# Cross-attention's value product as three fp32r passes, and two shared groups of a routed feed-forward layer in float32

### What is the reference?

```python
x = x + xattn(layernorm(x), ctx)                 # x: 2 x 1024 x 256, ctx: 2 x 77 x 256, float32
x = x + ffn(layernorm(x))

def xattn(x, context):                           # 8 heads of 64
    q, k, v = heads(x @ Wq), heads(context @ Wk), heads(context @ Wv)
    attn = softmax(q k^T * 64 ** -0.5, axis=-1)
    return concat_heads(attn v) @ Wo + bo

def ffn(x):                                      # 16 experts, 2 for each token, hidden 128; shared hidden 512
    scores, inds = top_k(softmax(x @ Wg.T), 2)
    scores = scores / sum(scores)
    h = silu(x @ We_gate[e].T) * (x @ We_up[e].T)
    y = sum over the two chosen e of scores[e] * (h @ We_down[e].T)
    shared = silu(x @ Ws_gate.T) * (x @ Ws_up.T) @ Ws_down.T
    return y + sigmoid(x @ Wsg.T) * shared
```

### What was edited?

- The turned probabilities are kept as a high part (fp32r, rounded by ScalarE in one copy of 640 columns) and a low part (VectorE's new subtraction `pt_rest` from PSUM). The folded values are split likewise (`vo_high_out` on ScalarE, `vo_rest` on GpSimd): those of the first context ahead of the loop, those of the second in steps 6 and 7, behind the shared weights. TensorE attends in three passes of five fp32r matmuls.
- VectorE's order in a step changes: the residual and the transposed tile's low part come ahead of the shift, and the maxima come at the end of the step before. A small negation moves from VectorE to GpSimd.
- The second to last shared group's down product is float32 too, as the last one was, without the split of its input.
- The first gathered results are loaded and added in two parts of two tiles instead of one of four.

```diff
@@ -64,6 +64,8 @@
     NG = T // SG
     NG_FIRST = 5
     SLICES_AHEAD = 2
+    NG_SPLIT = NG - 2
+    RESULT_PARTS = (0, 2), (2, 2), (4, 4), (8, 4), (12, 4)
...
+            early_sb("unused_too", [P, E * EW - 2 * B * KC * D - KD * 2 * SHID - SJ * D - B * KD * HM - D - KC * P])
+            pt_low = early_sb("pt_low", [P, KC, P], F32R)
+            with ExitStack() as first:
+                vt_all = first.enter_context(nc.sbuf_tensor("vt_all", [P, PAIRS * B * KC * P], F32))
+            vo_parts = early_sb("vo_parts", [P, B, 2, KC, D], F32R)
...
-        pt_sb = sb("pt_sb", [P, KC, P])
+        pt_high = sb("pt_high", [P, KC, P], F32R)
...
+        VO_PARTS = (0, 4), (4, 5)
+        SPLITS = [(0, 1)] + [(n,) for n in range(2, len(ws_slices))]
+        SPLIT_STEPS = len(SPLITS)
...
-            for q in range(T // G4):
+            for q, (t, size) in enumerate(RESULT_PARTS):
                 for c, buf in enumerate((first, second)):
-                    sp.dma_start(buf[:, q * G4:(q + 1) * G4, :],
+                    sp.dma_start(buf[:, t:t + size, :],
                                  results_dram[c * T * P:(c + 1) * T * P, :].rearrange("(p t) d -> p t d", p=P)[
-                                     :, q * G4:(q + 1) * G4, :]).then_inc(results_in[q][c], 16)
+                                     :, t:t + size, :]).then_inc(results_in[q][c], 16)
...
+            def vo_rest(b, part):
+                c0, c1 = VO_PARTS[part]
+                pool.wait_ge(S["vo_high_set"], b * len(VO_PARTS) + part + 1)
+                pool.tensor_tensor(vo_parts[0:KEYS[c1 - 1], b, LOW, c0:c1, :], vo_sb[0:KEYS[c1 - 1], b, c0:c1, :],
+                                   vo_parts[0:KEYS[c1 - 1], b, HIGH, c0:c1, :].bitcast(F32), ALU.subtract).then_inc(S["vo_split"], 1)
+
             xt_rest(0)
             xt_rest(1)
             rstd_first(0, 0, G4)
             xt_rest(2)
             normalize(0, 0)
+            vo_rest(0, 0)
+            vo_rest(0, 1)
             rstd_first(1, G4, 2 * G4)
             xt_rest(3)
             normalize(1, 1)
...
+                if SPLIT_STEPS <= t < SPLIT_STEPS + 2:
+                    vo_rest(1, t - SPLIT_STEPS)
...
             def attend(t):
-                pe.wait_ge(S["pt_set"], t + 1)
+                pe.wait_ge(S["pt_high_set"], t + 1)
                 if t >= 1:
                     pe.wait_ge(S["x2_set"], t)
-                for c in range(KC):
-                    if t == RANKS_AT and c == 2:
-                        pe.wait_ge(S["consts_set"], 1)
-                        pe.wait_ge(S["shifted"], T)
-                        ranks(0, quad[:, 1, 1, 0:R8 * E])
-                    last = mm(result_x, pt_sb[0:KEYS[c], c, :], vo_sb[0:KEYS[c], t // TB, c, :],
-                              start=(c == 0), stop=(c == KC - 1))
+                if t % TB == 0:
+                    pe.wait_ge(S["vo_split"], (t // TB + 1) * len(VO_PARTS))
+                for a, b in PASSES:
+                    if a == LOW:
+                        pe.wait_ge(S["pt_set"], t + 1)
+                    for c in range(KC):
+                        if t == RANKS_AT and (a, b, c) == (HIGH, LOW, 2):
+                            pe.wait_ge(S["consts_set"], 1)
+                            pe.wait_ge(S["shifted"], T)
+                            ranks(0, quad[:, 1, 1, 0:R8 * E])
+                        last = mm(result_x, (pt_high, pt_low)[a][0:KEYS[c], c, :], vo_parts[0:KEYS[c], t // TB, b, c, :],
+                                  start=(c == 0 and (a, b) == PASSES[0]), stop=(c == KC - 1 and (a, b) == PASSES[-1]))
                 last.then_inc(S["attn_in_ps"], 1)
...
-            def shared_out_last():
+            def shared_out_float32(g):
                 pe.wait_ge(S["wso_in"], 16)
-                pe.wait_ge(S["hp_set"], NG * SJ)
+                pe.wait_ge(S["hp_set"], (g + 1) * SJ)
                 for t in range(SG):
-                    n = (NG - 1) * SG + t
+                    n = g * SG + t
+                    if n < T - SG:
+                        pe.wait_ge(S["shared_added"], n - 1)
                     for j in range(SJ):
-                        last = mm(out_bank(n)[:, 0:D], hp_last[:, j, t * P:(t + 1) * P], wso_raw[:, j, :],
+                        last = mm(out_bank(n)[:, 0:D], hp_float32[:, (g - NG_SPLIT) * SJ + j, t * P:(t + 1) * P], wso_raw[:, j, :],
                                   start=(j == 0), stop=(j == SJ - 1))
                     last.then_inc(S["down_in_ps"], 1)
...
                 shared_in(g)
-                shared_out(g - 1)
-            shared_out_last()
+                if g - 1 < NG_SPLIT:
+                    shared_out(g - 1)
+                else:
+                    shared_out_float32(g - 1)
+            shared_out_float32(NG - 1)
...
+            def vo_high_out(b, part):
+                c0, c1 = VO_PARTS[part]
+                act.wait_ge(S["bo_set"], b + 1)
+                act.wait_ge(S["vo_set"], b * (KC - 1) + c1 - 1)
+                act.wait_ge(S["vo_in_ps"], (b + 1) * KC)
+                copy(vo_parts[0:KEYS[c1 - 1], b, HIGH, c0:c1, :], vo_sb[0:KEYS[c1 - 1], b, c0:c1, :]).then_inc(S["vo_high_set"], 1)
...
+            vo_high_out(0, 0)
+            vo_high_out(0, 1)
...
             def pt_out(t):
                 act.wait_ge(S["pt_in_ps"], t + 1)
-                copy(pt_sb[:, 0:KC - 1, :].rearrange("p c k -> p (c k)"), turned[:, 0, :])
-                copy(pt_sb[0:KEYS[-1], KC - 1, :], turned[0:KEYS[-1], 1, 0:P]).then_inc(S["pt_set"], 1)
+                if t >= 1:
+                    act.wait_ge(S["attn_in_ps"], t)
+                copy(pt_high[:, :, :].rearrange("p c k -> p (c k)"), turned_flat[:, 0:KC * P]).then_inc(S["pt_high_set"], 1)
...
+                if n == 3:
+                    act.wait_ge(S["attn_in_ps"], T)
...
+                if SPLIT_STEPS <= t < SPLIT_STEPS + 2:
+                    vo_high_out(1, t - SPLIT_STEPS)
...
-            n_last = (NG - 1) * SJ
+            n_last = NG_SPLIT * SJ
...
+            def pt_rest(t):
+                dve.wait_ge(S["pt_high_set"], t + 1)
+                v.tensor_tensor(pt_low[:, :, :].rearrange("p c k -> p (c k)"), turned_flat[:, 0:KC * P],
+                                pt_high[:, :, :].rearrange("p c k -> p (c k)").bitcast(F32), ALU.subtract).then_inc(S["pt_set"], 1)
...
@@ -1316,14 +1361,16 @@
             def step(t):
                 softmax = t + 2 < T
                 second = 1 <= t <= T
-                if softmax:
-                    maxima(t + 2)
-                    shift(t + 2)
                 if second:
                     residual(t - 1)
+                if 3 <= t and t != RANKS_AT:
+                    x2t_rest(t - 3)
+                if softmax:
+                    shift(t + 2)
+                if t < T:
+                    pt_rest(t)
                 if t == RANKS_AT:
                     choose_second(0)
-                if 3 <= t:
                     x2t_rest(t - 3)
                 if t == RANKS_AT - 2:
                     best(0)
@@ -1342,6 +1389,8 @@
                     invert(t + 2)
                 if t in TURNED_AT:
                     logits_read(TURNED_AT.index(t), result_1)
+                if t + 3 < T:
+                    maxima(t + 3)
                 if t == RANKS_AT:
                     count_before(0)
                     add_regions(0, quad[:, 1, 1, 0:R8 * E])
@@ -1360,13 +1409,13 @@
                 v.tensor_tensor(hp[:, n % 2, :], sg[:, n % 2, :], shared_bank(n)[:, ST:2 * ST],
                                 ALU.mult).then_inc(S["hp_set"], 1)
 
-            def hs_product_last(j):
-                n = (NG - 1) * SJ + j
+            def hs_product_float32(n):
                 dve.wait_ge(S["silu_set"], n + 1)
-                if j == 0:
+                if n == NG_SPLIT * SJ:
                     dve.wait_ge(S["xst_in_ps"], ET)
                     dve.wait_ge(S["kept"], ET)
-                v.tensor_tensor(hp_last[:, j, :], sg[:, n % 2, :], shared_bank(n)[:, ST:2 * ST], ALU.mult).then_inc(S["hp_set"], 1)
+                v.tensor_tensor(hp_float32[:, n - NG_SPLIT * SJ, :], sg[:, n % 2, :], shared_bank(n)[:, ST:2 * ST],
+                                ALU.mult).then_inc(S["hp_set"], 1)
 
             def hs_rest(n):
                 g, j = n // SJ, n % SJ
@@ -1385,6 +1434,7 @@
                 v.scalar_tensor_tensor(x_all[:, t, :], out_bank(t)[:, 0:D], sgate[:, t:t + 1],
                                        x_all[:, t, :], ALU.mult, ALU.add).then_inc(S["shared_added"], 1)
 
+            maxima(2)
             for t in range(T + 1):
                 step(t)
 
@@ -1530,17 +1580,19 @@
                     eh_rest(t + 2)
 
             def add_first(q):
-                group = slice(q * G4, (q + 1) * G4)
-                if q < TG - 1:
-                    dve.wait_ge(S["shared_added"], (q + 1) * G4)
+                t, size = RESULT_PARTS[q]
+                if t + size < T:
+                    dve.wait_ge(S["shared_added"], t + size)
```

(74 more changed lines are left out.)

### What does the profiler show before the change?

How to read it: one execution, slowest core, us unless ns; L and a number is a source line. 1 busy time by engine, 2 the same in 40 slices (tenths; PEclk the granted TensorE clock), 3 DMA queues, 4 the chain that set the end, 5 groups by cost and what they waited for, 6 DMA issues and landing times.

```text
span 252.4 us, 6300 instructions
## 1 busy us (share of the span) xinstructions
PE 243.3 (96%) x1843; PEld 229.4 (91%) x1843; DVE 189.8 (75%) x551; ACT 142.9 (57%) x390; POOL 147.8 (59%) x190
## 2 busy tenths in 40 slices
PE   6999999999999999999999999999999999999974
PEld 6898988997998998879999998999999999999973
DVE  0888788895786599557979489788888788833994
ACT  2735546565555464753456333788888888854200
POOL 8813679887456433777778740577777767770000
PEclk9999999999999999999999999999999999999999
DMA  6999993000000005899366634687776563225983
GB/s 209 373 381 365 336 278 7 0 3 0 0 0 3 1 0 169 281 360 392 119 185 199 194 130 123 173 264 213 199 201 200 175 184 132 87 105 170 377 339 138
DMA packets 31897, 44.57 MB, mean 177 GB/s; under 512 B 7115, under 2 KB 24728, under 8 KB 31608
## 3 DMA queue, kind: packets, MB, share of 16 engines
q1 hardware_dynamic: 23608, 26.77, 35.8%
q0 software_dynamic: 3792, 10.43, 11.0%
q10 hardware_dynamic: 4464, 6.97, 8.6%
HBM read 27.51 MB, written 18.77 MB: 183 GB/s over the span
## 4 chain that ended last, share of the span: by engine, by line
PE 68%; DVE 14%; DMA 5%; POOL 4%; issue 4%; ACT 2%; SPq 0%; DVEq 0%; ACTq 0%; POOLq 0%
PE quad L842 15%; PE result L634 10%; PE quad L764 9%; PE quad L609 8%; PE result L851 6%; PE result L778 5%; PE turned L829 4%; PE turned L621 3%; DMA we_sb<-results 2%; DMA attn_w<-in_wq_t 2%; PE turned L597 2%; POOL tokens_by_expert L517 2%; DVE probs L1194 2%; POOL results L558 2%; PE turned L788 1%
## 5 line engine op out<-in xcount | busy, mean ns | idle before, releaser
L558 POOL DMA_INDIRECT results<-expert_bufs,keep x47 | 49.7, 1057 | 29.4 <-ACT expert_bufs L1091 27.9
L842 PE MATMUL quad<-expert_bufs,rows 128*128 128x128 f32 x376 | 49.7, 275 | 0.2 <-ACT expert_bufs L1072 0.2
L842 PEld LDWEIGHTS quad<-expert_bufs,rows 128*128 128x128 f32 x376 | 46.0, 191 | 0.5 <-ACT expert_bufs L1072 0.5
L764 PE MATMUL quad<-x,wsi_high 128*128 128x256 f32 x224 | 40.9, 284 | 0.0
L517 POOL DMA_INDIRECT tokens_by_expert<-rows,pos x32 | 32.4, 1014 | 10.5 <-issue 7.6
L634 PE MATMUL result<-vo_sb,pt_sb 128*128 128x256 f32 (+1 forms) x160 | 37.9, 382 | 0.2
L764 PEld LDWEIGHTS quad<-x,wsi_high 128*128 128x128 f32 x224 | 34.5, 190 | 0.2
L634 PEld LDWEIGHTS result<-vo_sb,pt_sb 128*128 128x128 f32 (+1 forms) x160 | 29.5, 190 | 4.7 <-issue 0.7
L764 PE MATMUL quad<-x,wsi_low 128*128 128x256 f32 x112 | 31.5, 281 | 0.0
L851 PE MATMUL result<-wd_high,x 128*128 x94 | 28.2, 323 | 0.3 <-DVE x L1510 0.3
L1458 DVE COPY rows<-we_sb 128x512 f32 x47 | 28.0, 599 | 0.1
(11 more groups left out here) (199 smaller groups left out, 587.5 us busy)
## 6 DMA issues: line engine op xcount, KB each, us to landing
expert_bufs<-tokens_by_expert SPq DMA_DIRECT2D x47, 130.0 KB, 2.7
we_sb<-in_w_expert ACTq DMA_DIRECT2D x4, 1024.0 KB, 5.6
tokens_by_expert<-filler SPq DMA_DIRECT2D x1, 3968.0 KB, 23.9
tokens_by_expert<-tokens_by_expert SPq DMA_DIRECT2D x16, 130.0 KB
rows<-in_x_t SPq DMA_DIRECT2D x4, 512.0 KB, 11.0
expert_bufs<-in_w_expert ACTq DMA_DIRECT2D x1, 2048.0 KB, 15.2
rows<-results SPq DMA_DIRECT2D x4, 512.0 KB, 7.4
we_sb<-results SPq DMA_DIRECT2D x4, 512.0 KB, 8.1
```

The lines of the kernel that those rows point to most:

```text
L558: pool.indirect_dma_start(results_dram, bass.IndirectOffsetOnAxis(keep[:, t, 0:1].bitcast(U32), 0), ys[:, t % YS_RING, :], None).then_inc( ...
L764: last = mm(shared_bank(n)[:, half * ST:(half + 1) * ST], wsi[a][:, k, c:c + P], x2t_cols(b, k, g * ST, ST), start=(k == 0 and (a, b) == P ...
L842: last = mm(gu_bank(t)[:, part * P:(part + 1) * P], w_in[:, t % W_RING, c:c + P], xst[:, t % 2, k, :], start=(k == 0), stop=(k == KD - 1))
```

### How fast was the old version?

| | |
|---|---|
| time, median of 3 runs | 254.18 us (254.06 to 254.77) |
| profiled execution: time, span | 254.18 us, 252.4 us |
| granted clock of TensorE | 1.00 |
| TensorE busy | 243.3 us (96%) |
| VectorE busy | 189.8 us (75%) |
| GpSimd busy | 147.8 us (59%) |
| ScalarE busy | 142.9 us (57%) |
| attention loop, two turns of probabilities in a row | from 71.94 and from 76.57 us |
| stretch 66 to 90 us: TensorE, VectorE, GpSimd busy | 24.00, 16.36, 12.30 us |
| stretch 90 to 103 us: the same | 13.00, 12.33, 4.92 us |

### Did it help?

The edit saved 1.1% of the run time.

The changed kernel takes 251.5 us (median of 4 runs, 251.01 to 252.83), the kernel before 254.48 us beside it; the ratio is 0.9894 with a 95% interval of 0.9862 to 0.9926, so 2.7 us less of 254.5 us (1.9 to 3.5 us by the interval). The profiled execution took 251.01 us, its span is 249.3 us for 252.4 us before.

A forecast was written before the change was run, and what follows sets the result against it. The prediction took attention as bound by TensorE, with VectorE taking part of the gain. An expert stage 2.9 us earlier and 0.7 us in the tail gave 254.2 - 2.9 - 0.7 = 250.6 us, range 248.6 to 252.8.

The forecast's parts named there:

- TensorE's own term: Attention's value product: fifteen fp32r matmuls take 1.76 us for 2.16 us, 0.40 us less per tile, 6.4 us over 16 tiles.
- The loop over VectorE: Attention steps: one more subtraction takes VectorE from 3.6 to about 4.35 us, above TensorE's 4.23; a step saves 0.3 us.
- The forecast's way to a slower kernel: Attention loop: VectorE's subtraction, waiting for ScalarE's rounding, stretches it past 4.63 us, ending at 257.5 us; slower given 0.07.
- The loss in the full steps: From tile 12, VectorE full with router's choices: three more subtractions cost about 1.8 us net; first positions 1.9 us earlier.
- The way from the positions to the experts: GpSimd scatters without a gap from the first positions, tile loads wait for the last; expert stage starts 2.9 us earlier.
- The slack at the experts' start: Between tile loads of about 2 us and TensorE's first turn of a routed tile: about 1 us, added to the gain.
- The tail's term: Last float32 products: TensorE's 1.53 us wait for VectorE goes, less 0.87 us for the longer float32 group: 0.7 us won.

### Why was the prediction right, and where its steps missed?

The main cause of the outcome: TensorE's value products got 0.39 us shorter per tile, 6.2 us over 16 tiles, but attention alone made the kernel only 2.0 us faster, because the time goes through VectorE and GpSimd. VectorE got a subtraction of 0.73 us per tile, and with that subtraction alone left out the kernel was another 2.0 us faster (0.9817 of before for 0.9894). GpSimd scatters the tokens from the router's first positions on (the places of the tokens among the experts' rows), and its last scatter releases the experts' loads. Even without the subtraction its first scatter began 5.3 us earlier than before the change and its last only 4.1 us earlier (97.61 and 143.26 us for 102.95 and 147.36 us). Where all of the remaining 2.2 us went is not shown. The tail, changed alone, gave 0.66 us (0.9974). Together: 2.7 us, 251.5 us; 250.6 us with a range of 248.6 to 252.8 us was forecast. Direction and range held, the gain was put 0.9 us too high. That it was no more is in part luck: the first positions came 0.9 us earlier than forecast, which made up for more than half of the 1.4 us that was lost between them and the last scatter.

**TensorE's own term held.** Fifteen fp32r matmuls for one float32 product were put at 1.76 us from the time of other fp32r matmuls; the trace has 1.77 us for 2.16 us, 0.39 us less for 0.40 us forecast.

**The loop over VectorE was put too slow in plain steps.** A step of the attention loop was forecast at 4.35 us, bound by VectorE. The forecast's way to a slower kernel, a loop stretched past 4.63 us by VectorE's wait for ScalarE, did not occur. Two plain steps, with no other work than attention's, of the changed kernel run from one turn of probabilities to the next in 4.25 us (40.29, 44.54, 48.79 us), with both engines full:

```profile
34.00:42.00 8.00, 7.86 (x60) 7.30 (x60) 7.86 (x25) 4.60 (x9) 7.07 (x9) 1.00 0.92 110
42.00:46.00 4.00, 4.00 (x34) 4.00 (x34) 3.97 (x11) 2.87 (x6) 3.74 (x6) 1.00 0.01 2
46.00:60.00 14.00, 13.41 (x99) 12.02 (x98) 13.83 (x39) 8.53 (x17) 12.33 (x17) 1.00 0.01 1
```

(Stretch, length, busy time of TensorE, weight loads, VectorE, ScalarE and GpSimd, clock, DMA share, GB/s.) TensorE is busy 4.00 of 4 us and VectorE 3.97 us from 42 to 46 us. Between 34 and 42 and between 46 and 60 us, where steps hold statistics of the first norm as well, TensorE misses 0.14 and 0.59 us. Once, in step 8, it also waited, 0.3 us by the list of waits, for the low part of the second context's values, which GpSimd split in steps 6 and 7; the forecast did not have this. At TensorE's turn of tile 12's probabilities the changed kernel was at 84.21 us and the one before at 87.69 us: 3.5 us won for 3.7 us forecast.

**The loss in the full steps was put too high.** In steps 12 to 14 VectorE also works on the router's choices. Three more subtractions there were to cost 1.8 us, and the first positions to come 1.9 us earlier. They came 2.78 us earlier (99.08 for 101.86 us), so 0.7 us of the 3.5 us were lost, not 1.8. From the shift (VectorE's subtraction of the maxima) in step 12 to the positions the kernel before took 13.35 us and the changed one 13.92 us, 0.57 us more. By the timelines, two things kept this low. VectorE's new order put the residual and the transposed tile's low part of step 12, about 0.7 us, ahead of that shift, where VectorE had stood idle for 1.46 us. And the change moved a collision away: in the kernel before, one operation of VectorE, of a size that takes 0.29 us elsewhere, took 0.93 us beside GpSimd's normalization (timelines of the kernel before, GpSimd then VectorE, whose first line is that shift):

```profile
97.97 1.22 POOL L480 TENSOR_TENSOR probs<-probs,srec 128x616 f32<-128x616 f32 x1 [3.61 <-DVE srec L1208]
```

```profile
88.51 0.80 DVE L1194 TENSOR_TENSOR probs<-quad,smax 128x616 f32<-128x616 f32 x1 [1.46 <-PE turned L621]
...
94.83 0.29 DVE L1270 TENSOR_TENSOR oh<-eq,pick 128x128 f32<-128x128 f32 x1
...
98.41 0.93 DVE L1270 TENSOR_TENSOR oh<-eq,pick 128x128 f32<-128x128 f32 x1
```

**The way from the positions to the experts was taken as fixed, and it was not.** This is the step that failed. The forecast let the last scatter come as much earlier as the first positions, 1.9 us, and added 1.0 us of slack: 2.9 us. In the changed kernel the first scatter starts 2.70 us earlier (100.25 for 102.95 us), the last only 1.26 us earlier (146.10 for 147.36 us). Timelines of GpSimd, the changed kernel, then the kernel before:

```profile
100.25 1.24 POOL L531 DMA_INDIRECT tokens_by_expert<-rows,pos  x1 [0.93 <-DVE pos L1357]
...
128.96 1.56 POOL L531 DMA_INDIRECT tokens_by_expert<-rows,pos  x1 [0.30 <-issue]
...
146.10 0.96 POOL L531 DMA_INDIRECT tokens_by_expert<-rows,pos  x1 [0.30 <-issue]
```

```profile
102.95 1.25 POOL L517 DMA_INDIRECT tokens_by_expert<-rows,pos  x1 [0.94 <-DVE pos L1312]
...
147.36 0.96 POOL L517 DMA_INDIRECT tokens_by_expert<-rows,pos  x1 [0.30 <-issue]
```

Of the 1.44 us in between, 1.13 us are the scatters themselves (32 take 33.53 us for 32.40 us), about 0.3 us a wait of GpSimd at the second one for VectorE's last variances, which now stand behind the new subtraction. The scatters were as long (33.50 us) with that subtraction left out, so it is not what stretched them. That VectorE's operations stretch scatters is shown for the wide subtractions (1024 columns): with TensorE 1.2 us further ahead, two of the last scatters took 1.91 and 1.16 us beside them, and 0.96 us each when the subtractions were put behind them. The longest scatter of the changed kernel took 1.56 us for the usual 0.97 us, and began 0.21 us behind a VectorE operation of 752 elements on one partition (VectorE's timeline):

```profile
128.75 0.92 DVE L1482 TENSOR_TENSOR probs<-tiles_until,tile_no 1x752 f32<-1x752 f32 x1
```

Other traces bear this out, though no run moved this operation alone. In the kernel with the wide subtractions behind the scatters it began at 127.14 us, and the scatter at 127.28 us took 1.62 us. Where it began behind the start of a scatter, at 131.09 for 130.76 us in the kernel before, that scatter took 0.97 us. In these traces it goes by which of the two began first. For the other scatters longer than 0.97 us the cause rests on what overlaps in the trace. The Trainium skill (SBUF — State Buffer, section "SBUF: two separate sides") says that VectorE and GpSimd share a port pair under an exclusive lock: the operation that starts first holds it to its end and the other blocks, and a VectorE operation with two inputs in SBUF counts only against a GpSimd operation that reads SBUF. If a scatter, whose positions lie in SBUF, counts as such a read, the trace agrees with it where the subtraction came first: the one that began at 144.90 us, 0.16 us before a scatter, ended at 146.12 us, and the scatter at 146.97 us, 0.85 us behind it. Where both began together, at 146.10 us in the changed kernel, it agrees only in part: the scatter took 0.96 us and the subtraction 1.26 us for 1.21 us, so neither stood still to the other's end.

The loads of the experts' tiles, 1.22 us earlier, used up the slack, and TensorE waited 0.7 us for one. That the first down product of a routed tile still came 2.1 us earlier (155.90 for 158.04 us) goes with VectorE's splitting of the down weights: their last part began 2.3 us earlier (153.07 for 155.36 us), and before the change TensorE's first down product waited 0.3 us for VectorE. TensorE's own path had won little more: GpSimd's last reciprocal root, behind four scatters, let the last normalized tile be turned only 2.3 us earlier.

**The slack at the experts' start was right in sign and used up.** The forecast took about 1 us between the landing of the loads and TensorE's need of them; the first down product came 2.1 us earlier with loads 1.2 us earlier, which fits 0.9 us. A delay of 2.14 us put among the scatters made the changed kernel 4.3 us slower, so nothing is left there. How much slack the kernel before had was not tried.

**The tail's term held.** 0.7 us was forecast from a wait of TensorE of 1.53 us, which was to go, less 0.87 us for the longer product; the tail changed alone gave 0.66 us (0.25 to 1.1 us by its interval), and with attention changed the tail makes 0.9921 into 0.9894. The mechanism is only partly as forecast: in the run with the tail alone TensorE still waited 1.0 us before the last products, since a pair of results had landed late.

### What carries over to other kernels?

When a bottleneck engine is relieved, follow the slower chains to the next point where they meet it: here 6.2 us of TensorE's work became 2.0 us, because one more VectorE operation per tile and a queue of 32 GpSimd scatters set the next stage's start. Count on such a queue to stretch when VectorE's operations slide over it: an edit that only let TensorE run ahead by 1.2 us made the kernel 1.3% slower (1.0026 of before for 0.9894). And where an experiment opens a new wait in TensorE, read the granted clock behind it before the wait's length is taken for its price.

### What did the runs show of the hardware?

- A scatter issued by GpSimd (128 rows of 1,040 bytes) took 0.96 us alone and 1.91 us when VectorE had begun a float32 subtraction of 1024 columns from two inputs in SBUF 0.16 us before it. With the subtraction moved away it took 0.96 us again. A VectorE operation of 752 elements on one partition that began 0.21 us before a scatter went with 1.56 us; one that began 0.33 us behind a scatter's start left it at 0.97 us.
- TensorE's granted clock fell to its lower level of 1.2 GHz (0.52 from 155 to 157 us, 0.50 in other runs) after TensorE, busy without a gap until then, had waited 2.6 and 0.7 us for loads; it was below 1.00 between 153 and 157 us, while TensorE was busy again, and at 2.4 GHz (1.00) from 157 us on. With waits of 1.3 and 0.8 us it fell too (0.66 and 0.50 from 151 to 155 us). In the changed kernel it stayed at 1.00 behind a wait of 0.7 us at the experts' start, and also behind one of 1.5 us (106.6 to 108.1 us). The first down product came 2.95 us later (158.85 for 155.90 us) where the loads were issued 1.39 us later. Eight small matmuls took 1.91 us at the low clock and 1.06 us at the high one, so most of the other 1.6 us goes to the clock.
- A delay of 2.14 us in GpSimd's queue cost 4.3 us at the end: again a scatter took 1.87 us beside such a subtraction, and the granted clock was 0.50 from 155 to 159 us, behind waits of 2.5 and 0.4 us.
